# State-space scan: du*B of seven half states of each pass by VectorE instead of by turning on TensorE

**Profiler page.** How to read it: one execution, slowest core, us unless ns; L and a number is a source line. 1 busy time by engine, 2 the same in 40 slices (tenths; PEclk the granted TensorE clock), 3 DMA queues, 4 the chain that set the end, 5 groups by cost and what they waited for, 6 DMA issues and landing times. The chain is left out here.

```text
span 765.4 us, 11531 instructions
## 1 busy us (share of the span) xinstructions
PE 603.8 (79%) x3818; PEld 484.2 (63%) x3818; DVE 566.6 (74%) x909; ACT 497.3 (65%) x964; POOL 462.1 (60%) x419
## 2 busy tenths in 40 slices
PE   4866999867799887779987878799665885878763
PEld 2335867656596667668665877788542574757652
DVE  3058967869888786998879689897951496978960
ACT  1359859986875998786699869799512333444322
POOL 1005855769586668958655888699652645576412
PEclk9966999989899998989999899989995786989976
DMA  5031312212141221313222132323000000000000
GB/s 164 2 111 43 101 66 60 70 42 83 61 121 55 60 77 48 97 43 98 58 71 69 51 90 75 91 83 108 4 15 14 28 15 14 28 29 15 15 28 28
DMA packets 39206, 44.52 MB, mean 58 GB/s; under 512 B 4838, under 2 KB 22443, under 8 KB 39147
## 3 DMA queue, kind: packets, MB, share of 16 engines
q1 hardware_dynamic: 38010, 43.76, 19.2%
q10 hardware_dynamic: 1136, 0.02, 0.1%
HBM read 39.31 MB, written 2.36 MB: 54 GB/s over the span
## 5 line engine op out<-in xcount | busy, mean ns | idle before, releaser
L423 POOL TENSOR_TENSOR hC<-h,c_all 128x512 f32<-128x512 f32 x256 | 330.8, 1316 | 176.6 <-issue 90.1
L596 ACT ACTIVATE dA<-delta,a_neg 128x512 f32<-128x512 f32 x256 | 169.6, 713 | 28.4 <-DVE h L868 28.2
L587 ACT ACTIVATE duB<-duT,b_tok 128x256 f32<-128x256 f32 x416 | 176.5, 499 | 0.1
L1209 PE MATMUL p_tr<-ident,duB 128*128 128x128 f32 x832 | 137.7, 292 | 47.8 <-DVE h L868 31.5
L1220 PE MATMUL p_y<-ident,hC 128*128 128x128 f32 x1024 | 162.3, 284 | 11.4 <-DVE gate L850 5.8
L868 DVE TENSOR_TENSOR_SCAN h<-dA,p_tr 128x512 f32<-128x512 f32 x128 | 150.6, 1203 | 22.7 <-PE p_tr L1209 11.6
L1209 PEld LDWEIGHTS p_tr<-ident,duB 128*128 128x128 f32 x832 | 101.8, 149 | 94.2 <-issue 65.8
L868 DVE TENSOR_TENSOR_SCAN h<-dA,h_last,p_tr 128x512 f32<-128x512 f32 x128 | 154.7, 1257 | 0.0
L1220 PEld LDWEIGHTS p_y<-ident,hC 128*128 128x128 f32 x1024 | 126.7, 148 | 16.4 <-POOL hC L423 11.7
L1119 PE MATMUL p_a<-xnT,w_conv 128*128 128x512 f32 x128 | 60.8, 607 | 0.8 <-DVE w_conv L927 0.8
L1207 PE MATMUL p_tr<-duB,duT 128*128 128x128 f32 x384 | 53.5, 285 | 0.3
(11 more groups left out here) (149 smaller groups left out, 917.0 us busy)
## 6 DMA issues: line engine op xcount, KB each, us to landing
c_all<-c_scratch SPq DMA_DIRECT2D x128, 256.0 KB, 3.1
x_in<-in_L_attn_a_x_dram SPq DMA_DIRECT2D x4, 512.0 KB, 3.9
x_res<-in_L_attn_a_x_dram SPq DMA_DIRECT2D x8, 256.0 KB, 4.0
xa<-xs SPq DMA_DIRECT2D x8, 256.0 KB, 2.6
out_dram<-ob SPq DMA_DIRECT2D x8, 256.0 KB, 2.3
h<-in_L_attn_a_conv_w_dram SPq DMA_DIRECT2D x1, 512.0 KB, 6.7
w_in<-in_L_attn_a_W_in_dram SPq DMA_DIRECT2D x1, 256.0 KB, 4.8
emb<-in_L_attn_b_pos_emb_dram SPq DMA_DIRECT2D x16, 0.2 KB
```

What stands on the lines that cost most here:

```text
L423: pool.tensor_tensor(hC[:, k, :], h[:, k, :], c_all[:, q % NC, :], ALU.mult).then_inc(s_hC, 1)
L587: last = nc.scalar.activation(duB[:, q % NQ, t, :], duT[:, first:first + DI], ACT.Copy, scale=b_tok[:, col:col + 1])
L596: nc.scalar.activation(dA[:, q % NQ, dt, :], delta[:, first:first + HALF], ACT.Exp, scale=a_neg[:, dt * NS + i:dt * NS + i + 1]).then_inc( ...
L1209: last = nc.tensor.transpose(o, duB[:, q % NQ, t, dt * P:(dt + 1) * P], ident[:, :])
```

**Starting point.**

| | before |
|---|---|
| time, median of 3 | 771.37 us |
| profiled execution: its time, its span | 767.18 us, 765.4 us |
| busy PE, PEld | 603.8 us (79%), 484.2 us (63%) |
| busy DVE | 566.6 us (74%) |
| busy ACT | 497.3 us (65%) |
| busy POOL | 462.1 us (60%) |
| first and last scan start | 60.8 us, 559.5 us |
| DMA | 44.52 MB, mean 58 GB/s |

**Computes.**

```python
# x: (4, 1024, 128), d_inner 256, d_state 16, float32
x = x + mamba(layernorm(x)); x = x + ffn(layernorm(x))
x = x + attention(layernorm(x)); x = x + ffn(layernorm(x))

# inside mamba
delta = softplus(dt @ W_dt + b_dt); A = -exp(A_log)
def step(h, inp):
    d_t, B_t, C_t, u_t = inp
    dA = exp(d_t[:, :, None] * A)
    h = dA * h + d_t[:, :, None] * B_t[:, None, :] * u_t[:, :, None]
    y = einsum('bdn,bn->bd', h, C_t)
    return h, y
```

**Change tried.** For the half states 8, 10, 12, 13, 15, 16 and 18 VectorE multiplies du (which stays in `z_exp` with channels on the partitions) by a row of B that is read back broadcast from the scratch, and scans from that result in SBUF. ScalarE and TensorE do nothing for du*B of these. Of the six half states with diagonals two stay (25 and 31). The scratch holds B beside C; three more tiles of 128x512 hold rows of B, and for that the buffers of the feed-forward weight product now share space with `yg` and the bias row is kept once, with one load in the place of four.

```diff
-        f_brow = sb("f_brow", [1, TPH, DM])
+        f_brow = sb("f_brow", [1, DM])
...
+        b_all = sb("b_all", [P, NBR, HALF], mamba)
+        f_wT, f_a1, f_a2, f_pT = (yg[:, 0, k * DM:(k + 1) * DM] for k in range(4))
...
-        DVE_Q = (8, 10, 15, 16, 25, 31)
+        DVE_Q = (25, 31)
+        MUL_Q = (8, 10, 12, 13, 15, 16, 18)
+        TURNED = [v for v in range(NU) if v // 2 not in MUL_Q]
...
-                sp.dma_start(c_scratch[turn + 1], xdbl[R + NS:XD, :]).then_inc(s_cst_dram, 16)
+                sp.dma_start(bc_scratch[turn + 1], xdbl[R:XD, :]).then_inc(s_cst_dram, 16)
...
+                    for m in MUL_Q:
+                        if q == min(m + 4, NSH - 1):
+                            slot, times = b_load(b, m)
+                            k = b * len(MUL_Q) + MUL_Q.index(m)
+                            if k >= NBR:
+                                sp.wait_ge(s_mul, 2 * (k - NBR) + 2)
+                            sp.dma_start(b_all[:, slot, :], bc_scratch[b, m % NS, m // NS * HALF:(m // NS + 1) * HALF].partition_broadcast(P)
+                                         ).then_inc(s_bld[slot], 16)
...
-                    if q not in DVE_Q:
+                    if q not in DVE_Q and q not in MUL_Q:
                         spread(q)
...
+            def multiply(b, q, dt):
+
+                half = q // NS
+                slot, times = b_load(b, q)
+                if dt == 0:
+                    dve.wait_ge(s_bld[slot], 16 * times + 16)
+                    dve.wait_ge(s_du, b * DT + DT)
+                    if q - NQ in MUL_Q:
+                        dve.wait_ge(s_scan, b * NU + 2 * q - 6 + SCAN0)
+                    else:
+                        dve.wait_ge(s_tr, turned_by(b, 2 * q - 6) + TR0)
+                nc.vector.tensor_tensor(du_b(q, dt), z_exp[:, dt, half * HALF:(half + 1) * HALF], b_all[:, slot, :], ALU.mult).then_inc(s_mul, 1)
...
-                dve.wait_ge(s_tr, b * NU + v + 1 + TR0)
+                if q in MUL_Q:
+                    dve.wait_ge(s_mul, multiplied_by(b, q, dt))
+                else:
+                    dve.wait_ge(s_tr, turned_by(b, v + 1) + TR0)
...
-                nc.vector.tensor_tensor_scan(h[:, k, :], dA[:, q % NQ, dt, :], p_tr[:, k, :],
+                nc.vector.tensor_tensor_scan(h[:, k, :], dA[:, q % NQ, dt, :], du_b(q, dt) if q in MUL_Q else p_tr[:, k, :],
...
+                    if (v + 2) // 2 in MUL_Q:
+                        multiply(b, (v + 2) // 2, v % 2)
...
-                        turn_back(b, v + AHEAD)
+                        if v + AHEAD in TURNED:
+                            turn_back(b, v + AHEAD)
```

More of the change, by code:

```diff
@@ L50, in build_hybrid_block @@
     of = out.rearrange("s (j p) c -> p s j c", p=P)
-    c_scratch = nc.dram_tensor("c_scratch", [NB, NS, L], F32).ap()
+    bc_scratch = nc.dram_tensor("bc_scratch", [NB, 2 * NS, L], F32).ap()
     ctx = ExitStack()
@@ L124, in build_hybrid_block @@
         ffn_t = sb("ffn_t", [P, 2, HALF], mamba)
-        NQ, NC = 4, 8
+        NQ, NC, NBR = 4, 8, 3
         dA = sb("dA", [P, NQ, DT, HALF], mamba)
@@ L190, in build_hybrid_block @@
         s_cld = [sem(f"c_loaded{i}") for i in range(NC)]
+        s_bld = [sem(f"b_loaded{i}") for i in range(NBR)]
+        s_mul = sem("du_times_b")
         s_zmin, s_zexp, s_zln, s_delta, s_du = sem("z_capped"), sem("z_exp_ready"), sem("z_ln_ready"), sem("delta_ready"), sem("du_ready")
@@ L264, in half_of, with turned_by, multiplied_by, b_load @@
             return 2 * b + c + 1
-        DVE_Q = (8, 10, 15, 16, 25, 31)
+        DVE_Q = (25, 31)
+        MUL_Q = (8, 10, 12, 13, 15, 16, 18)
+        TURNED = [v for v in range(NU) if v // 2 not in MUL_Q]
+        def turned_by(b, v):
+            return b * len(TURNED) + sum(w < v for w in TURNED)
+        def multiplied_by(b, q, dt):
+            return 2 * (b * len(MUL_Q) + MUL_Q.index(q)) + dt + 1
+        def b_load(b, q):
+            k = b * len(MUL_Q) + MUL_Q.index(q)
+            return k % NBR, k // NBR
         def duB_ready(b, q):
-            mine = [k for k in range(NSH) if (k in DVE_Q) == (q in DVE_Q)]
+            mine = [k for k in range(NSH) if (k in DVE_Q) == (q in DVE_Q) and k not in MUL_Q]
             return s_duB[q in DVE_Q], b * len(mine) + mine.index(q) + 1
+        def du_b(q, dt):
+            return duB[:, q % NQ, 2 * dt:2 * dt + 2, :].rearrange("p a b -> p (a b)")
         def b_diag(q):
@@ L288, in build_hybrid_block @@
         NW1 = 10
-        NW2 = 3 + TPH + 4 + 3 + 1 + NH
+        NW2 = 3 + 1 + 4 + 3 + 1 + NH
         @block.sync
@@ L316, in sp_turn @@
                     sp.wait_ge(s_hC, b * NU + 2 * (q - NC) + 2 + HC0)
-                    sp.dma_start(c_all[:, q % NC, :], c_scratch[b, i, half * HALF:(half + 1) * HALF].partition_broadcast(P)
+                    sp.dma_start(c_all[:, q % NC, :], bc_scratch[b, NS + i, half * HALF:(half + 1) * HALF].partition_broadcast(P)
                                  ).then_inc(s_cld[q % NC], 16)
@@ L334, in _ @@
             load_x_in(1)
[L335 to L339, removed]
+            sp.dma_start(f_wT, ffn_wT).then_inc(s_w2, 16)
+            sp.dma_start(f_a1, ffn_a1).then_inc(s_w2, 16)
+            sp.dma_start(f_a2, ffn_a2).then_inc(s_w2, 16)
+            sp.dma_start(f_brow[:, :], ffn_b.rearrange("(a n) -> a n", a=1)).then_inc(s_w2, 16)
             for w, src in ((w_q, Wq), (w_k, Wk), (w_v, Wv), (w_o, Wo)):
@@ L582, in spread @@
                     half, i = q // NS, q % NS
-                    act.wait_ge(s_tr, b * NU + 2 * q - 6 + TR0)
+                    if q - NQ in MUL_Q:
+                        act.wait_ge(s_scan, b * NU + 2 * q - 6 + SCAN0)
+                    else:
+                        act.wait_ge(s_tr, turned_by(b, 2 * q - 6) + TR0)
                     for t in range(TPH):
@@ L811, in diagonal @@
                 half, i = q // NS, q % NS
-                dve.wait_ge(s_tr, b * NU + 2 * q - 6 + TR0)
+                if q - NQ in MUL_Q:
+                    dve.wait_ge(s_scan, b * NU + 2 * q - 6 + SCAN0)
+                else:
+                    dve.wait_ge(s_tr, turned_by(b, 2 * q - 6) + TR0)
                 first = side(b, TT * NS) + half * TPH * NS
@@ L833, in z_min @@
                     wait_emptied(dve, turn, f"z{k}")
+                if turn >= 0:
+                    dve.wait_ge(s_mul, multiplied_by(turn, MUL_Q[-1], 1))
                 for dt in range(DT):
@@ L942, in _ @@
             dve.wait_ge(s_pprep, 1)
-            nc.vector.tensor_copy(f_pT[:, :], p_tr[:, 0, 0:DM]).then_inc(s_prep, 1)
+            nc.vector.tensor_copy(f_pT, p_tr[:, 0, 0:DM]).then_inc(s_prep, 1)
             dve.wait_ge(s_pprep, 2)
@@ L1185, in do_ffn @@
                     wait_emptied(pe, turn - 1 + c, f"hT{c}")
-                    nc.tensor.matmul(start_job(turn, f"ffn{c}"), ones_row[:, :], f_brow[:, :, :].rearrange("a t n -> a (t n)"),
+                    nc.tensor.matmul(start_job(turn, f"ffn{c}"), ones_row[:, :], f_brow[:, :].unsqueeze(1).to_broadcast([1, TPH, DM]),
                                      start=True, stop=False, skip_group_check=True)
@@ L1301, in _ @@
             pe.wait_ge(s_w2, 16 * NW2)
-            nc.tensor.matmul(p_tr[:, 0, 0:DM], f_a1[:, :], f_wT[:, :], start=True, stop=True).then_inc(s_pprep, 1)
+            nc.tensor.matmul(p_tr[:, 0, 0:DM], f_a1, f_wT, start=True, stop=True).then_inc(s_pprep, 1)
             pe.wait_ge(s_prep, 2)
-            nc.tensor.matmul(p_tr[:, 1, 0:DM], f_pT[:, :], f_a2[:, :], start=True, stop=True).then_inc(s_pprep, 1)
+            nc.tensor.matmul(p_tr[:, 1, 0:DM], f_pT, f_a2, start=True, stop=True).then_inc(s_pprep, 1)
             nc.tensor.matmul(p_tr[0:1, 0, HALF // 2:HALF // 2 + DM], bv_col[:, :], w_o[:, :], start=True, stop=True).then_inc(s_pprep, 1)
@@ L1386, in ffn @@
                 pe.wait_ge(c_tanh, j)
-                nc.tensor.matmul(p_a[:, 1, :], ones_row[:, :], f_brow[:, :, :].rearrange("a t n -> a (t n)"), start=True, stop=False,
+                nc.tensor.matmul(p_a[:, 1, :], ones_row[:, :], f_brow[:, :].unsqueeze(1).to_broadcast([1, TPH, DM]), start=True, stop=False,
                                  skip_group_check=True)
```

**Outcome.** Slower: a run takes 3.1% more time than it did.

| | before | after |
|---|---|---|
| time, median of 4 | 772.51 us | 798.04 us (790.84 to 801.33) |
| ratio | | 1.0311, 95% interval 1.0221 to 1.0402 |
| profiled execution, span | 765.4 us | 799.6 us |
| busy PE | 603.8 us | 594.1 us |
| busy DVE | 566.6 us | 623.3 us |

TensorE and ScalarE lost work as planned, though TensorE's busy time fell by only 9.7 us, where about 32 were forecast (four times 8). VectorE gained 56.7 us, twice the 27 us forecast (four times 6.8). GpSimd, whose instructions the change doesn't touch, gained 39.3 us.

A forecast was written before the change was run, and what follows sets the result against it. The prediction took TensorE to bound the changed stretch in passes with convolution, with VectorE setting it afterwards in the second. Three passes gaining 3 us and a fourth costing 1 gave -8 us: 763 us, range 755 to 773.

The forecast's parts named there:

- TensorE sets the pace in front of and in the changed units: Units 16 to 37 and the convolution there: TensorE busy 41.50 of 42 us in the second pass, falling to about 34.
- VectorE gains 6.8 us a pass: Units 16 to 37 of each pass: 14 added multiplies cost VectorE 9.5 us, four dropped diagonals return 2.7 us.
- The loads of B came in time: Changed units: loads of B are few and issued some four half states ahead of use; no cost was given.
- Three passes give 3 us each, the fourth costs 1: Three passes with convolution gain 3 us each; the fourth, without it, loses 1 us to VectorE's added work.
- The multiplies slow GpSimd's hC at SBUF: Part of the case for slower: added multiplies delay GpSimd's product hC at SBUF; with VectorE's added work, 780 us.
- the way to the other side: VectorE already limits most of a pass: 6.8 us show in the fourth, about 1 in each other; 780 us, slower 0.13.

**Why the prediction was wrong.**

**The cause of the slowdown.** The changed scans read both inputs from SBUF, and here such a scan did not run beside GpSimd's product h times C (hC), which reads SBUF too: the one waited for the other. With the product du*B written to PSUM and all else left as in the change but for one wait that guards the bank, the kernel took 761.7 us against 798.0 with it in SBUF and 771.0 for the kernel before (median of 7 executions taken with these runs). The scans of the seven half states took 1.21 us alone and mostly 2.29 us behind a running product of GpSimd; 35 of the 39 that began under one were stretched, and none of the 115 PSUM scans that did with 0.1 us or more of it left. With GpSimd only filling its output with a constant in these units, none of the 56 SBUF scans was stretched. In the kernel before, moving nothing but this operand to SBUF made it 12.3 us slower (783.3 against 771.0 us). In the profiled executions 10.7 us of that lie in the fourth pass, and 3.3 us in a later part that the edit doesn't touch.

**TensorE sets the pace in front of and in the changed units (right).** It was busy for 49.08 of 51.60 us from scan 14 to scan 38 of the second pass (of 64 scans a pass). Without the turning, and with the product in PSUM, it was busy for 42.36 us there, 6.7 us less, where about 7.5 were forecast.

**VectorE gains 6.8 us a pass: 14 multiplies at the diagonal's 678 ns, less four diagonals (the step that failed).** The sum counted the new multiplies and put the scans' new operand at nothing: it left them at their old 1.2 us, though the diff moves their second operand from PSUM to SBUF. In the changed kernel the 56 scans took 75.5 + 28.1 = 103.6 us; at the 1.22 us of the run in which GpSimd only filled its output they would take 68. That is 35.5 us, or 8.9 us a pass, for which the sum had no term and gave no reason. With 5.9 us more for the multiplies (44.2 against 38.3) it makes up the 41.4 us by which VectorE is busier than with the product in PSUM (623.3 against 581.9), and the time differs by 36.3 us.

The price of a multiply itself was right: with the product in PSUM 56 of them took 38.3 us, 684 ns each, and in the changed kernel 790. The sum did leave out that the copies of 128x2 between the scans, 22.2 us before, fell to 15.8 us in the changed kernel and 15.6 with the product in PSUM. There VectorE's busy time rose by only 15.3 us over the whole kernel (566.6 to 581.9), not by 27. The loads of B came in time, as forecast: VectorE waited 1.9 us for them in all.

**Three passes give 3 us each, the fourth costs 1 (near once the contention is gone, save for the fourth).** With the product in PSUM the stretch from scan 14 to scan 38 changed by -3.6, -3.3, -3.4 and +3.3 us, -7.0 in sum where -8 was forecast. That the time was 761.7 us where 763 was forecast is in part luck: three passes gave 10.3 us for the 9 forecast, and the fourth cost 3.3 for 1. The fourth pass had 2.6 us free on VectorE (37.74 of 40.30 us), so more of the 5.4 us that it gained there showed than the 1 us assumed. With the contention the same stretch changed by +1.4, +5.4, +5.4 and +14.5 us.

**"The multiplies slow GpSimd's hC at SBUF", as part of the way to the other side (seen, but with too small a price and the wrong victim).** This way was priced at 780 us, together with VectorE's added work showing in full in the fourth pass. hC did rise from 1316 to 1446 ns on average. But the run with the product in PSUM whose multiplies took their second input from PSUM as well gave 761.1 us with hC at 1295 ns, the same as the 761.7 us with hC at 1376: with prompt scans, slower products of GpSimd cost nothing measurable. What costs most is VectorE standing still for about 1.08 us in a scan, with the rest of its queue behind it. The Trainium skill, in "SBUF — State Buffer", section "Summary: rules for kernel authors", states that the second of two such instructions to issue is blocked until the first has finished. The trace agrees for 35 of the 39 scans that began under hC: one that began 1.21 us ahead of hC's end ended 1.07 us behind it. In the 4 others the scan went first, although hC's record had started about 0.43 us earlier.

**What stays open.** The preamble of the changed kernel's profiled execution was 4.3 us longer than before at a granted TensorE clock of 0.83 (of 2.4 GHz) against 1.00 between 20 and 40 us. The run with the product in PSUM has the same preamble in its code, reached the first scan at 61.1 us and had 1.00 there, so this is no price of the changed work in it; what lowered the clock wasn't tried. The part behind the last scan's start was 3.5 us longer, and 3.3 us longer in the kernel before with SBUF scans, whose code there is unchanged; this isn't explained either. In pass 4 the clock fell from 0.92 to 0.66, and to 0.69 with the product in PSUM, where TensorE was busy for 31.56 of 43.60 us. VectorE sets the pace of both. The clock is not the main part of the loss: at the same mean clock of 0.872 one execution of the changed kernel took 790.84 us, and two with the product in PSUM took 760.92 and 763.49. A smaller share of it was neither shown nor excluded.

**What to carry to other kernels.**

When an operand of VectorE moves from PSUM to SBUF, count its SBUF inputs: with two of them, the scans and multiplies here did not overlap a GpSimd product that reads SBUF, and the duration of a scan alone (1.21 us) doesn't show it. Look in the trace for a duration with two levels and set it against what GpSimd ran at its start; here writing the product to PSUM made a loss of 3.1% a gain of 1.1%. An engine's free time in a stretch absorbs such waits, so the price is read pass by pass: in the kernel before with its scans' operand moved to SBUF, the collisions cost nothing in the passes that TensorE sets and 10.7 us in the one that VectorE sets.

**What the runs showed of the hardware.**

- Waiting for the other engine is inside the busy time of the records. VectorE looked busier by 32.6 us in the kernel before with its scans' operand in SBUF, which gave it no instruction more (566.6 to 599.2 us), and GpSimd by 39.2 us. In the kernel after, a busy share of VectorE of 98% (53.90 of 54.80 us) was partly waiting.
- The wait is a full one, not a sharing of speed. In the kernel after and in the kernel before with SBUF scans, 62 scans ended 1.08 to 1.09 us after the hC under which they began, with 0.16 us of it left as with 1.2 us. Of the scans that began with that much of it left, only the 4 that went first did not.
- The collision goes both ways, mostly by order of start (35 of 39 scans). In the kernel after, an hC that started 0.16 us after a multiply took 1.65 in place of 1.28 us; a multiply that started at 107.76 us under a running hC took 1.77 in place of 0.66 us:

```profile
107.71 0.14 DVE L924 COPY h_last<-h 128x2 f32<-128x2 f32 x1
107.76 1.77 DVE L859 TENSOR_TENSOR duB<-z_exp,b_all 128x512 f32<-128x512 f32 x1
```

- A small copy with one input, in SBUF, was stretched as well. In the kernel before with SBUF scans, a copy of 128x2 took 1.17 us right behind a scan at 499.54 us, where it takes 0.14 at other times (498.36). It ended at 502.02, 0.03 us after an hC that had started at 499.80 and taken 2.19 us, and so it was with all 24 copies of over 1 us. No run varied the copy alone. VectorE, then GpSimd:

```profile
498.36 0.14 DVE L878 COPY h_last<-h 128x2 f32<-128x2 f32 x1
...
499.54 1.38 DVE L869 TENSOR_TENSOR_SCAN h<-dA,z_exp 128x512 f32<-128x512 f32 x1
500.85 1.17 DVE L878 COPY h_last<-h 128x2 f32<-128x2 f32 x1
```

```profile
499.80 2.19 POOL L424 TENSOR_TENSOR hC<-h,c_all 128x512 f32<-128x512 f32 x1
```
